# Masked graph attention on one core: adjacency loaded in half row blocks through four slots

### What is the reference?

```python
def reference(x, adj, input, weight):          # x, input: 6144 x 128; adj: 6144 x 6144 int32; weight: 128 x 128
    h = relu(layernorm(x))
    scores = einsum('md,de,ne->mn', h, weight, input)
    scores = where(adj > 0, scores, -2**32 + 1)
    return x + softmax(scores / 0.07, axis=1) @ input
```

### What was edited?

An adjacency load now brings three units (half a row block, 12 KB of each row) instead of six. There are four slots of three units instead of two of six, so the tile has the same size. The first row block is spread over slots 0 and 1, loads 2 and 3 follow it without a wait, and each later load waits for three masked units of its slot, three loads ahead of use instead of one. The wait counts of `make_mask` follow the new numbering. The split of the tiles between TensorE and the crossbar (`DMA_TILES`) is as before.

```diff
-ADJ_RING = 2
-ADJ_UNITS = 6
+ADJ_RING = 4
+ADJ_UNITS = 3
@@ load_first_adj
-                sp.dma_start(adj_in[:, 0, u], blocks_of(adj)[0, 0, :, u * UNIT:(u + 1) * UNIT]
+                sp.dma_start(adj_in[:, u // ADJ_UNITS, u % ADJ_UNITS], blocks_of(adj)[0, 0, :, u * UNIT:(u + 1) * UNIT]
                              ).then_inc(first_adj_loaded[u], 16)
@@ load_adj
+                block, first = k * ADJ_UNITS // UNITS, k * ADJ_UNITS % UNITS * UNIT
                 s = k % ADJ_RING
                 if k >= ADJ_RING:
                     sp.wait_ge(masked_done, ADJ_UNITS * (k - ADJ_RING + 1))
                 sp.dma_start(adj_in[:, s].rearrange("p t n -> p (t n)"),
-                             blocks_of(adj)[k // X_BLOCKS, k % X_BLOCKS]
+                             blocks_of(adj)[block // X_BLOCKS, block % X_BLOCKS, :, first:first + ADJ_UNITS * UNIT]
                              ).then_inc(adj_loaded[s], 16)
@@ make_mask
-                    dve.wait_ge(adj_loaded[s], 16 * (k // ADJ_RING + s))
+                    loads = k // ADJ_RING + (1 if s >= UNITS // ADJ_UNITS else 0)
+                    dve.wait_ge(adj_loaded[s], 16 * loads)
```

### Where does the old version spend its time?

The page is one execution under the profiler, slowest core; times in us unless marked ns, Lnnn a source line. Parts: engine busy times, 40 slices in busy tenths (PEclk is TensorE's granted clock), DMA queues, the critical chain, the costliest instruction groups (busy, mean ns, idle before and its releaser), DMA issues. The chain is left out here.

```text
span 933.0 us, 21523 instructions
## 1 busy us (share of the span) xinstructions
PE 903.7 (97%) x7527; PEld 664.4 (71%) x7527; DVE 814.0 (87%) x1605; ACT 721.4 (77%) x1562; POOL 595.1 (64%) x894
## 2 busy tenths in 40 slices
PE   7769999999999999999999999999999999999987
PEld 4336777777777777777777777777777777777776
DVE  5778998998988989989989989899899899998863
ACT  5768777878877877877778778778777777887785
POOL 4786756756656666567566566666665675665554
PEclk9989999999999999999999999999999999999999
DMA  9459999999999999999999999999999999999956
GB/s 310 203 211 218 278 278 285 254 259 304 268 264 265 294 256 250 275 310 260 265 312 264 242 306 292 234 266 279 286 266 263 288 273 253 291 288 253 258 112 114
DMA packets 348059, 243.70 MB, mean 261 GB/s; under 512 B 330928, under 2 KB 340400, under 8 KB 341936
## 3 DMA queue, kind: packets, MB, share of 16 engines
q1 hardware_dynamic: 347952, 242.33, 101.6%
HBM read 157.35 MB, written 3.15 MB: 172 GB/s over the span
## 5 line engine op out<-in xcount | busy, mean ns | idle before, releaser
L426 POOL TENSOR_TENSOR planes<-probs,planes 128x256 f16<-128x256 f32 x624 | 451.8, 749 | 293.2 <-ACT planes L631 293.2
L805 DVE CUSTOM_DVE_ANT_0 probs<-ps_scores,adj_in,s_unscale 128x1024 f32<-128x1024 f32 x288 | 368.1, 1278 | 17.2 <-PE ps_scores L487 7.4
L639 ACT ACTIVATE probs<-probs,exp_bias 128x1024 f32<-128x1024 f32 x288 | 331.5, 1151 | 18.6 <-DVE exp_bias L820 18.6
L617 ACT CAST pt_hi<-ps_pt 128x512 f16<-128x512 f32 x264 | 154.1, 584 | 153.1 <-PE ps_pt L503 151.8
L826 DVE TENSOR_TENSOR pt_lo<-ps_pt,pt_hi 128x512 f16<-128x512 f32 x264 | 180.6, 684 | 70.6 <-ACT pt_hi L617 69.6
L529 PE MATMUL ps_out<-v_pair,planes_t 128*128 128x256 f16 x1248 | 238.2, 273 | 1.4 <-DMA planes_t<-planes 1.4
L485 PE MATMUL ps_scores<-ut_hi,h_hi 128*128 128x512 f16 x576 | 220.0, 382 | 9.5 <-DVE unit_max L805 6.7
L631 ACT CAST planes<-probs 128x256 f16<-128x256 f32 x624 | 217.9, 403 | 11.9 <-DMA planes_t<-planes 10.2
L786 DVE TENSOR_SCALAR adj_in<-adj_in 128x1024 f32<-128x1024 int32 x288 | 221.6, 769 | 2.0 <-DMA adj_in<-adj 1.8
L531 PE MATMUL ps_out<-v_pair,planes_t 128*128 128x128 f16 x1248 | 222.1, 219 | 0.0
L486 PE MATMUL ps_scores<-ut_lo,h_hi 128*128 128x512 f16 x576 | 219.5, 381 | 0.0
(11 more groups left out here) (69 smaller groups left out, 491.2 us busy)
## 6 DMA issues: line engine op xcount, KB each, us to landing
adj_in<-adj SPq DMA_DIRECT2D x47, 3072.0 KB, 11.2
planes_t<-planes SPq DMA_TRANSPOSE x312, 4.0
probs<-v SPq DMA_DIRECT2D x6, 512.0 KB, 7.7
adj_in<-adj SPq DMA_DIRECT2D x6, 512.0 KB, 8.5
y<-out_sb SPq DMA_DIRECT2D x24, 128.0 KB, 2.5
x_in<-x SPq DMA_DIRECT2D x5, 512.0 KB, 4.1
x_in<-x SPq DMA_DIRECT2D x1, 384.0 KB, 7.7
x_in<-x SPq DMA_DIRECT2D x1, 128.0 KB, 2.3
```

The lines of the kernel that those rows point to most:

```text
L426: last = nc.gpsimd.tensor_tensor(planes[:, s, 1, :, b, :], p, planes[:, s, 0, :, b, :], ALU.subtract)
L639: nc.scalar.activation(piece, piece, ACT.Exp, bias=exp_bias[:, b:b + 1], scale=1.0, accum_out=unit_sum[:, j % 2, b, u:u + 1]).then_inc(exp ...
L805: nc.vector.tensor_tensor_reduce(out=probs[:, slot[j, b, u], :], in0=ps_scores[:, n % 2, :], in1=adj_in[:, n // ADJ_UNITS % ADJ_RING, n % ...
```

### How long did it take before?

| | before |
|---|---|
| median of 3 runs | 938.02 us (935.61 to 940.69) |
| profiled execution, own time | 934.83 us |
| profiled execution, span | 933.0 us |
| TensorE busy (PE) | 903.7 us, 97% |
| VectorE busy (DVE) | 814.0 us, 87% |
| ScalarE busy (ACT) | 721.4 us, 77% |
| GpSimd busy (POOL) | 595.1 us, 64% |
| moved by DMA | 243.70 MB, mean 261 GB/s |

### What did the forecast say?

The prediction took TensorE to bound the kernel; of at most 1.8 + 1.4 = 3.2 us removable it counted 1 us, with added issues costing nothing: 938 - 1 = 937 us, between 933 and 943 us, chance 0.76 of staying within 0.5%.

### What happened to the run time?

New time over old: 1.0245, so slower.

The changed kernel is slower: 960.98 us (median of four runs, 957.4 to 964.54) against 937.42 us for four runs of the kernel before, a ratio of 1.0245 with a 95% interval of 1.0215 to 1.0276. The profiled execution has a span of 955.7 us, 22.7 us more than before.

A forecast was written before the change was run, and what follows sets the result against it.

The forecast's parts named there:

- TensorE bounds, so only a wait of TensorE can cost: From 100 to 900 us TensorE is full (200.00 and 199.37 of 200 us), so transfers cost only through its waits, start or tail.
- The share above 1: The DMA queue's share, 1.07 and 1.04 in the two stretches, named only in the case for a slower kernel.
- Half loads land in about 6 us, so turned tiles are held up for less: DMA queue: half loads land in about 6 us, half of 11.2, so tiles turned by the crossbar are delayed less.
- The added issues are 27 us, spread over a queue that mostly waits for GpSimd, and cost nothing: Sync engine: 47 more issues of 0.571 us, together 27 us, fit into a queue mostly waiting for GpSimd.
- The turned tiles have slack, since almost nothing waits for them: Tiles turned by the crossbar already arrive early enough; TensorE stood only 1.4 us in one wait for one.
- At most 3.2 us can be gained: Removable waits: VectorE's 1.8 us for adjacency plus TensorE's 1.4 us for a turned tile; 1 us counted.
- The other side: Full DMA queue: 27 us of added issues delay turned tiles until TensorE waits, 965 us; chance 0.12 of over 0.5% slower.

### Why was the prediction wrong?

**The cause.** The loss of 23.6 us (ratio 1.0245) comes from twice as many separate adjacency loads among the crossbar transposes, all issued in one order by the sync engine into a DMA queue with next to no room. The tiles behind a load are held up until it is nearly in: the sync engine came past a load (to the end of the second transpose behind it) after 11.0 us with whole loads, and after 7.4 us with half loads, which is 14.9 us for the same bytes. The adjacency packets took 439.5 us per DMA engine instead of 390.7 us, 1.0 us over their usual time for each load in both kernels. Two runs show that it is the separate loads on a full queue. With the same half loads issued two in a row, once in a row block, the sync engine came past both after 11.2 us, the packets took 393.3 us again and the kernel 942.1 us: nearly four fifths of the loss was gone (0.53% slower than the kernel before, not 2.45%) with the number of loads unchanged. With a third of the adjacency bytes left out, and the loads, their order and their slots unchanged, the kernel took 933.6 us: without the full queue there was no loss. Not shown is which of the two has no room first, the DMA engines or the sync engine's own time for issuing.

**"TensorE bounds, so only a wait of TensorE can cost": right, and not enough.** TensorE was busy for 799.4 of 800 us in the middle of the kernel before, and it stayed the only engine through which the loss could reach the end. But the queue was a second limit just behind it. Before the change the DMA queue had no packet in flight for only 0.9% of that stretch, at a share of 1.07. The share above 1 was given little weight because almost nothing waited; here it stood for a queue with next to no room.

**"Half loads land in about 6 us, so turned tiles are held up for less": wrong, and the step that failed.** The landing was scaled with the bytes, from 11.2 us. It measured 7.4 us, and two of these make 14.8 us and not 11.2. The longest landing of a tile did fall, from 13.6 to 9.9 us, as forecast, but the median went from 4.0 to 6.5 us, and from the finished planes to the landing a tile took 11.0 us in the mean instead of 8.7. The tiles were held up for less time by each load and for more by all of them. The Trainium skill's page "DMA: Bandwidth & Descriptors", section "Rules for kernel authors", advises at least 1 MiB per DMA for the highest bandwidth. Loads of 1.5 MB keep to that, and standing apart among transposes they still lost 23.6 us here.

**"The added issues are 27 us, spread over a queue that mostly waits for GpSimd, and cost nothing": wrong, by a misread row.** This is the sync engine's row of waits in the kernel before, from 100 to 900 us (us in total, times, longest us):

```profile
SPq L323 <- POOL planes L426: 355.8, 175, 8.7
```

The engine was not waiting for these planes: all 312 tiles had theirs finished before their issue began, 3.0 us before it in the mean. Between its instructions the sync engine was idle for only 17.7 of the 800 us, and with the half loads for 1.8 us. Nearly all of the 355.8 us were time spent inside issues, among them those of the transposes behind a load.

**"The turned tiles have slack, since almost nothing waits for them": wrong.** It was read from TensorE's wait for turned tiles, 1.4 us in all. The slack that mattered was on the producer's side: ScalarE fills a ring of six planes, and in the kernel before it had already waited 10.2 us for the crossbar. After the change it waited 38.6 us, VectorE's wait for the halves that ScalarE casts (`pt_hi`) went from 69.6 to 99.2 us, and TensorE's wait for a free score bank from 6.7 to 22.1 us. That 10.2 us was the sign in the profile of a limit about to bind. With three adjacency slots instead of four the kernel took 972.0 us; doubling the ring of planes there took ScalarE's wait away and still left 958.3 us, and VectorE, which had not waited for adjacency, then waited 45.3 us for it. So the ring has a part of 1.4% there, and the rest of the wait moved to the other user of the queue. The total of ScalarE's wait is no measure of the loss: with the half loads issued two in a row it was 36.1 us, and the kernel took 942.1 us.

**"At most 3.2 us can be gained": right.** The 1.8 us in which VectorE waited for adjacency did go to nothing, and nothing came of it.

**The other side, a queue with no room for 27 us of added issues, which ends at 965 us: right in the full queue and nearly in the time, its price not borne out alone.** The price was 47 more issues of 0.57 us, and the issues of loads did take 28.5 us more (56.6 against 28.1 us). Issued two in a row, the half loads are as many and their issues took 46.6 us, but the kernel was only 0.5% slower. So the number of issues does not make the loss by itself; what part their time has is open, since the sync engine still had 5.5 us of idle time there and 1.8 us with the half loads apart.

**What stays open.** Whether the DMA engines or the sync engine's issuing ran out of room first is not shown. Forty-six added loads of 64 KB cost 18.6 us, took 28.7 us of the sync engine and brought 17 us of packet time, so they do not tell the two apart. Why a load's packets take longer than usual is not shown either, only that they do, by 1.0 us for each separate load; with half loads 0.40 of it lies in the middle of the load and not at its edges. With three loads to a row block the adjacency packets took another 47.3 us but the kernel only 13.5 us more (974.5 us), so packet time, in which packets of one engine overlap, is not lost time one to one. The 0.5% that half loads issued two in a row still cost was not explained. The Trainium skill's page "DMA: Bandwidth & Descriptors", section "Issuing engines are not separate DMA queues", says that DMAs from different issuing engines end up on the same DMA engines. Loads issued from another engine were not tried here, so no run shows whether that would help.

### What carries over to other kernels?

When one engine issues both bulk loads and crossbar transposes into a DMA queue that is never empty, count how often it turns from one to the other and keep the loads together; here, pieces of a load cost little only where they stood next to each other. A DMA share near or above 1 can be a limit even while the waits on it are short, and the first small waits of a producer for its ring (10 us here) can tell where it will show. A longer ring here took in a part and moved the wait to the queue's other user; loads kept together took most of the loss away, and fewer bytes all of it. Check a row of waits of the issuing engine against the times of its issues: 355.8 us of waiting by the row were 17.7 us of idle time here.

### What did the runs show of the hardware?

- A 24 KB packet of adjacency usually took 912 ns and a 12 KB one 460 ns, so the smaller piece alone costs almost nothing (345.9 against 342.9 us over the whole kernel). Among crossbar transposes a packet of a whole load took up to 2652 ns.
- A load among transposes took about 1.0 us of packet time over the usual, whether it brought 3 MB, 1.5 MB or 1 MB; two 1.5 MB loads in a row took as much over it as one 3 MB load (47.4 against 47.8 us in all), though the transposes' packets then took 519.6 us instead of 507.8.
- The issue of the second transpose behind a load lasted until the load was nearly in: with whole loads 7.1 us in the mean, against 1.4 us for the third, ending 0.2 us (median) before the landing.
- Forty-six loads of only 64 KB, each put among the transposes, made the kernel 18.6 us slower.
